# Cross attention: q's parts made by whole-width operations and crossed by three transfers; other fill products

## The edit

For pairs 2 to 7 of each group, the high part of q is made by one ScalarE operation over 128 partitions into slot 0 (before: two over 64), and the low part by one VectorE operation over 128 (before: two over 64). Three transfers then lay the halves where the score products want them (before: two): the high part of head 1 from slot 0 to slot 1, the low part of head 1 beside it, and, after both have landed, the low part of head 0 over the place in slot 0 that the first was read from. Pairs 0 and 1 stay as they were. At the start of the causal attention, fill products with 64 or 32 stationary columns over 256 moving columns of fp32, each into its own range of output partitions, take the place of some of the fills with 128 by 512: 10 old and 6 new where 16 old stood, and 4 old and 4 new where 10 old stood.

```diff
--- before.py
+++ after.py
@@ -196,6 +196,15 @@
     for _ in range(n):
         pe.matmul(bank[:].rearrange("p (a b) -> p a b", b=P), K["identr"][:],
                   K["identr"][:].unsqueeze(1).to_broadcast([P, GN // P, P]), start=True, stop=True)
+
+
+def keep_busy_in_columns(pe, bank, K, n, wide):
+
+    tables = K["const"]
+    for _ in range(n):
+        for c in range(0, P, wide):
+            pe.matmul(bank[c:c + wide, 0:2 * P], tables[:, C_ID:C_ID + wide], tables[:, C_ID:C_ID + 2 * P],
+                      start=True, stop=True)
 
 
 def part_high(act, out, psum, scale=None):
@@ -832,6 +841,10 @@
 
         own_rows = (slice(0, XD), slice(XD, P))
 
+        def q_moved(j):
+
+            return 32 + 48 * (j // 2)
+
         PT = (s["probs_placed_by_scalar"], s["probs_placed_by_vector"])
         ML = (s["k_low_moved_even"], s["k_low_moved_odd"])
         MQ, MK = (s["q_moved_even"], s["q_moved_odd"]), (s["k_moved_even"], s["k_moved_odd"])
@@ -852,10 +865,21 @@
                     for rows in own_rows:
                         sp.dma_start(klst[j % 2][rows, hp, :].bitcast(F32),
                                      kl[own_rows[hp], j % 2, :].bitcast(F32)).then_inc(ML[j % 2], 16)
-                sp.wait_ge(s["q_low"], j + 1)
-                for hp in range(2):
-                    sp.dma_start(qst[own_rows[1 - hp], j % 2, hp, :].bitcast(F32),
-                                 ql[own_rows[hp], :].bitcast(F32)).then_inc(MQ[j % 2], 16)
+                if j < 2:
+                    sp.wait_ge(s["q_low"], j + 1)
+                    for hp in range(2):
+                        sp.dma_start(qst[own_rows[1 - hp], j % 2, hp, :].bitcast(F32),
+                                     ql[own_rows[hp], :].bitcast(F32)).then_inc(MQ[j % 2], 16)
+                else:
+                    sp.wait_ge(s["q_high"], j + 1)
+                    sp.dma_start(qst[own_rows[0], j % 2, 1, :].bitcast(F32),
+                                 qst[own_rows[1], j % 2, 0, :].bitcast(F32)).then_inc(MQ[j % 2], 16)
+                    sp.wait_ge(s["q_low"], j + 1)
+                    sp.dma_start(qst[own_rows[1], j % 2, 1, :].bitcast(F32),
+                                 ql[own_rows[1], :].bitcast(F32)).then_inc(MQ[j % 2], 16)
+                    sp.wait_ge(MQ[j % 2], q_moved(j) - 16)
+                    sp.dma_start(qst[own_rows[1], j % 2, 0, :].bitcast(F32),
+                                 ql[own_rows[0], :].bitcast(F32)).then_inc(MQ[j % 2], 16)
 
         @block.gpsimd
         def _(pool):
@@ -890,7 +914,7 @@
                 u, hp = n // 2, n % 2
                 j, b = u // 2, u % 2
                 if b == 0 and hp == 0:
-                    pe.wait_ge(MQ[j % 2], 32 * (j // 2 + 1))
+                    pe.wait_ge(MQ[j % 2], q_moved(j))
                     pe.wait_ge(MK[j % 2], 64 * (j // 2 + 1))
                     pe.wait_ge(ML[j % 2], 64 * (j // 2 + 1))
                 if n >= 3:
@@ -1016,8 +1040,11 @@
                 if which == 0:
                     if j >= 2:
                         act.wait_ge(s["scores_ready"], 4 * (j - 1))
-                    for hp, r in enumerate(own_rows):
-                        ins = act.activation(qst[r, j % 2, hp, :], bank_of(j, which)[r, :], ACT.Copy)
+                    if j < 2:
+                        for hp, r in enumerate(own_rows):
+                            ins = act.activation(qst[r, j % 2, hp, :], bank_of(j, which)[r, :], ACT.Copy)
+                    else:
+                        ins = act.activation(qst[:, j % 2, 0, :], bank_of(j, which)[:], ACT.Copy)
                     ins.then_inc(s["q_high"], 1)
                 else:
                     if j:
@@ -1119,9 +1146,12 @@
                 if which == 0:
                     dve.wait_ge(s["q_high"], j + 1)
                     if j:
-                        dve.wait_ge(MQ[(j - 1) % 2], 32 * ((j - 1) // 2 + 1))
-                    for hp, r in enumerate(own_rows):
-                        ins = part_low(dve, ql[r, :], bank_of(j, which)[r, :], qst[r, j % 2, hp, :])
+                        dve.wait_ge(MQ[(j - 1) % 2], q_moved(j - 1))
+                    if j < 2:
+                        for hp, r in enumerate(own_rows):
+                            ins = part_low(dve, ql[r, :], bank_of(j, which)[r, :], qst[r, j % 2, hp, :])
+                    else:
+                        ins = part_low(dve, ql[:], bank_of(j, which)[:], qst[:, j % 2, 0, :])
                     ins.then_inc(s["q_low"], 1)
                 else:
                     dve.wait_ge(s["k_high"], j + 1)
@@ -1291,9 +1321,15 @@
 
         @block.tensor
         def _(pe):
-            keep_busy(pe, OB[1], K, 16)
+            keep_busy(pe, OB[1], K, 6)
+            keep_busy_in_columns(pe, OB[1], K, 2, P // 2)
+            keep_busy(pe, OB[1], K, 2)
+            keep_busy_in_columns(pe, OB[1], K, 1, P // 2)
+            keep_busy(pe, OB[1], K, 2)
             transposes_in(pe, xr, ident, TB, KD, s["y_normed"], s["y_turned"])
-            keep_busy(pe, OB[1], K, 10)
+            keep_busy(pe, OB[1], K, 2)
+            keep_busy_in_columns(pe, OB[1], K, 1, P // 4)
+            keep_busy(pe, OB[1], K, 2)
             pe.wait_ge(s["y_low"], KD)
 
             for t in range(GT):
```

## What the kernel has to compute

```python
x = x + _L0_attn_ref(_layernorm(x), ...)
x = x + _L0_xattn_ref(_layernorm(x), ctx_1024, ctx_1024, mask, Wq, Wk, Wv, Wo, 16)
x = x + _L0_ffn_ref(_layernorm(x), ...)
...
qh, kh, vh = proj_heads(q, Wq), proj_heads(k, Wk), proj_heads(v, Wv)    # 16 heads of 64
scores = jnp.einsum('bhqd,bhkd->bhqk', qh, kh) + attn_mask
probs = jax.nn.softmax(scores, axis=-1)
ctx = jnp.einsum('bhqk,bhkd->bhqd', probs, vh)
...
return jnp.einsum('bse,de->bsd', ctx, Wo)
```

## Baseline

| what | value |
|---|---|
| median of three runs | 1363.91 us |
| profiled execution, span | 1366.9 us |
| PE busy | 1235.4 us (90%) |
| DVE busy | 919.3 us (67%) |
| ACT busy | 667.5 us (49%) |
| transfers b_qst <- b_ql | 64, median 2.3 us from issue to landing |
| fill products, whole kernel | 184, 50.5 us of PE busy |

### Profiler output for the unedited kernel

One profiled execution on the slowest core, in us unless ns is written; L12 is line 12 of the kernel. 1 busy time (PEld: TensorE's weight loads), 2 busy tenths in 40 slices (PEclk: granted clock), 3 DMA queues, 4 the chain that ended last, 5 costly groups with the idle time before them and its releaser, 6 DMA issues. The chain is left out here.

```text
span 1366.9 us, 25049 instructions
## 1 busy us (share of the span) xinstructions
PE 1235.4 (90%) x8314; PEld 1094.1 (80%) x8314; DVE 919.3 (67%) x2895; ACT 667.5 (49%) x1471; POOL 307.2 (22%) x345
## 2 busy tenths in 40 slices
PE   5879998989999899889998989999896489999997
PEld 4669988957899797679988957899796468888886
DVE  6767767767576787567767766576776875555554
ACT  4636626663565475536627652565474322333232
POOL 2201005140000431300005140000430183333332
PEclk9999999999999999999999999999998589999999
DMA  6025400010551001025400010651701002222221
GB/s 254 1 64 134 112 17 1 1 63 1 128 137 46 17 1 63 1 63 135 113 17 1 2 62 1 140 132 40 292 1 35 9 15 40 40 39 34 38 39 24
DMA packets 45658, 80.35 MB, mean 59 GB/s; under 512 B 8448, under 2 KB 18176, under 8 KB 45024
## 3 DMA queue, kind: packets, MB, share of 16 engines
q1 hardware_dynamic: 37376, 69.19, 18.7%
q0 software_dynamic: 6720, 9.18, 4.1%
q10 hardware_dynamic: 1440, 0.39, 0.1%
HBM read 28.01 MB, written 8.78 MB: 27 GB/s over the span
## 5 line engine op out<-in xcount | busy, mean ns | idle before, releaser
L1051 ACT ACTIVATE b_pp<-b_pp,b_nm 128x256 f32<-128x256 f32 x256 | 116.0, 501 | 70.8 <-DVE b_nm L1089 69.9
L927 PEld LDWEIGHTS bank<-b_va,b_pt 128*128 128x128 f32 x1024 | 130.0, 194 | 4.6
L927 PE MATMUL bank<-b_va,b_pt 128*128 128x65 f32 x1024 | 130.5, 272 | 0.0
L1386 PE MATMUL bank<-c_v,c_pt 128*128 128x68 f32 x768 | 102.2, 269 | 4.2 <-DVE c_pt L1622 3.7
L1386 PEld LDWEIGHTS bank<-c_v,c_pt 128*128 128x128 f32 x768 | 97.2, 191 | 8.0 <-DVE c_pt L1622 7.2
L100 PE MATMUL bank<-e_up_low,e_xh 128*128 x210 | 90.6, 432 | 7.6 <-DVE e_xl L208 6.1
L1089 DVE CUSTOM_DVE_ANT_0 b_pp<-bank,mask 128x256 f32<-128x256 f32 x256 | 97.0, 418 | 0.0
L1924 ACT ACTIVATE e_th<-bank 128x512 f32<-128x512 f32 x35 | 21.0, 601 | 153.8 <-PE bank L102 153.8
L1810 POOL DMA_INDIRECT out<-e_ys,e_ids x35 | 56.4, 1612 | 146.4 <-DVE e_ys L2053 146.3
L1364 PE MATMUL bank<-c_kv,c_qv 128*128 128x128 f32 (+1 forms) x512 | 89.2, 298 | 0.0
L1289 POOL TENSOR_SCALAR c_qv<-c_rot,const 128x512 fp32r<-128x512 f32 x48 | 74.3, 1566 | 64.4 <-ACT c_rot L1502 64.4
(11 more groups left out here) (404 smaller groups left out, 3647.1 us busy)
## 6 DMA issues: line engine op xcount, KB each, us to landing
b_kst<-b_kh SPq DMA_DIRECT2D x128, 128.0 KB, 2.3
k_low_twice<-b_kl SPq DMA_DIRECT2D x128, 128.0 KB, 2.4
b_qst<-b_ql SPq DMA_DIRECT2D x64, 128.0 KB, 2.3
raw_up<-in_w SPq DMA_DIRECT2D x4, 768.0 KB, 10.1
raw_down<-in_w SPq DMA_DIRECT2D x4, 768.0 KB, 12.0
XN<-in_x SPq DMA_DIRECT2D x5, 512.0 KB, 3.3
context<-in_ctxT SPq DMA_DIRECT2D x4, 512.0 KB, 5.3
mask<-in_mask SPq DMA_DIRECT2D x4, 512.0 KB, 5.9
```

What stands on the lines that cost most here:

```text
L927: ins = pe.matmul(O2[u % 2][:, at:at + VW], pt[:, n % 2, kt * S + qt * P:kt * S + (qt + 1) * P], va[:, b * QT + kt, 2 * j + hp, :], start= ...
L1051: act.activation(pp[:, n % 3, qt, :], pp[:, n % 3, qt, :], ACT.Exp, bias=nm[:, n % 4, qt:qt + 1], scale=-1.0).then_inc(s["probs_exp"], 1)
L1386: ins = pe.matmul(OB[u % 2][:, at:at + AKV * AVW], pt[:, n % 4, i * P:(i + 1) * P], v[:, b * QT + kt].rearrange("p a b -> p (a b)"), start ...
```

## A guess before measuring

TensorE was taken as the limit, busy for all 10.00 us of the cross-attention stretch; engine savings and the added transfer counted nothing, fills gave 0 to 2 us less: 1363.0 us, range 1359.5 to 1368.0.

## On the chip

The edit cost 1.0% of the run time.

The changed kernel took 1378.99 us (median of four executions, 1370.88 to 1382.38), the kernel before 1363.76 us beside it: a ratio of 1.0105, 95% interval 1.0084 to 1.0125. It is slower by about 1%. The profiled execution was the shortest of the four, 1370.88 us with a span of 1369.1 us, so this one trace holds only part of the loss. The trace of the kernel before is of a long execution (span 1366.9 us, mean granted clock 0.961 against 0.966 here), so the two spans differ by 2.2 us only.

A forecast was written before the change was run, and what follows sets the result against it.

The forecast's parts named there:

- the engines' savings are worth nothing: Cross attention, pairs 2 to 7: 14 and 16.5 us less busy time on ScalarE and VectorE, credited as nothing, both having spare time.
- A pair is projected five heads ahead of its use, so this stays hidden too.: Cross attention: the added transfer in a row, some 2.3 us later q less about 1.3 us, costs nothing.
- The credit of about 1.3 us: Cross attention: q's parts are ready about 1.3 us sooner, set against 2.3 us for the added transfer.
- The price of a fall of the clock: Ahead of the projection behind the second fill set: one fall to the lower clock costs 1.6 us (5.50 against 3.90).
- the strongest way to slower: Shorter second fill set idles TensorE before the projection; two clock falls per group, about 1376 us; slower overall given 0.22.
- they can move the end: Causal attention's start: shorter fills save at most 0.2 us per group, perhaps about 1 us in group 1.
- The price of a narrow product: Fills: one fp32 product of 256 columns takes about 0.23 us, from four of 512 columns in 1.96 us.
- the first set: First set of fills in the causal attention: stays at about 3.7 us, or shortens if the narrow products overlap.
- The projection waits for the low parts: Behind the second fill set: low parts end at 456.31, old fills at 456.52, so at most 0.2 us gained per group.
- the forecast 1.9 us: Second set of fills: falls from 2.57 to about 1.9 us with products one after another.
- The lower clock at the first group's fills: Group 1's fills, 5.50 us partly at the lower clock: overlapping narrow products may give about 1 us.

## Looking back

### Why the prediction was wrong

The prediction was 1363.0 us, no measurable change; the kernel took 1378.99 us, 1.05% more (0.84 to 1.25%). Main cause: q's parts now cross the partitions by three transfers instead of two, the third issued only when the others have landed, and for the last of the eight pairs of heads in each of the four groups this third transfer lands after TensorE wants the scores. TensorE, which sets the end here, idles, and in the last group its clock falls to the lower level behind the idle time. Over the four groups the late start and the fall lost 7.9 us in one trace of the changed kernel and 8.8 us in another. With the last pair of each group alone put back to the old operations and two transfers, the whole change takes 1367.31 us instead of 1376.85 us, so that about two thirds of the loss is one pair in eight. The new fill products, by themselves 0.20% (0.08 to 0.32%), are the second cause.

**That the engines' savings are worth nothing was right.** VectorE lost 15.9 us of work and ScalarE 16.6 us. With the wide operations in pairs 2 to 6 alone and the old fills, where no wait arose ahead of the last pair, the kernel took 1364.59 us beside 1364.51 us before (0.00 to 0.24% more): TensorE fills that stretch without a gap, and the shorter work on the other engines gained nothing.

**The step that failed: "A pair is projected five heads ahead of its use, so this stays hidden too."** The distance was counted on TensorE, from the projection to the use. What sets q's readiness is the one queue that moves everything. Its transfers go out in program order: four of k's high part, which wait until an earlier pair's buffer is free, four of k's low part, then q's, at about 0.6 us of issue each. For the last pair of the second group of the kernel before, the last transfer of q went out at about 417.5 us and landed 2.3 us later, and the scores started at 421.51: 1.7 us to spare, not five heads. In the third group it was 1.6 us, and in the first and the last, where one issue took 1.5 us, 0.7 and 0.8 us.

The change makes the third transfer wait until the two before it have landed, 2.36 us behind the second in the trace of the second group. The last pair came 0.58 us late in that group, 0.95 us in the third, and 2.0 and 2.6 us in the first and the last, where four issues took about 3.75 us instead of 2.4 to 2.5. The Trainium skill, DMA: Bandwidth & Descriptors, section "Two DMAs through the same engine are not ordered", says that a transfer that depends on another has to be held back by the issuing engine until the first one's semaphore is full. The kernel does so, and the trace shows the third issue 2.36 us behind the second.

**The credit of about 1.3 us was nothing as well.** Against the 2.3 us of the added transfer the prediction set some 1.3 us by which q's parts are ready sooner. They are: in the second group q's low part was done 6.5 us ahead of the time at which TensorE came to the last pair, instead of 5.2. But it then stood behind k's transfers in the queue, and q's first transfer left 4.6 us ahead of that time in both kernels. So q landed about 2.2 us later there, and not 1 us, which the 1.7 us to spare would have covered.

The earlier pairs had more room, 2.7 to 5.5 us in the trace before and still 0.6 to 3.1 us in that of the change, because TensorE also had projections of the next pairs to do among their heads: every two heads took 5.00 us there, and 3.62 us in the last two such steps ahead of the last pair, which have none. When the same three transfers were kept with the old fills and only the order in the queue was changed for the last pair, q's first two ahead of k's low part, the waits of the second and the third group vanished (0.58 and 0.45 us were left in the first and the last), and the time was within its uncertainty of before (+0.09%, -0.09 to +0.27%); in the old order the same work cost 0.41%.

**The price of a fall of the clock was about right, its place was not.** The prediction named as the strongest way to slower a clock that falls ahead of the projection, behind the shortened second set of fills, at 1.6 us for each fall, 1376 us in all. No trace shows one there: TensorE idles for 0.42 us ahead of that projection and the clock stays up. In the trace of the changed kernel the fall came behind the last pair's wait in the last group, where the stretch to the output projection took 14.39 us instead of 12.76, and in another execution 15.82. The 1376 us lie near the measured time by luck: they come by another road.

**The fills: right that they can move the end, wrong in size and sign.** The price of a narrow product was read from a row of four records of an fp32 product of 512 columns in 1.96 us, taken for four products. The same line's 64 records belong to 32 products: an fp32 product leaves two records here, so the row was two products, and one of 256 columns is about 0.49 us by that row, not 0.23; in the changed kernel its two records start 0.21 us apart, about 0.43 us in all. The second error went the other way: the narrow products of a set do overlap. Four 64-column products took 1.02 us and four 32-column ones 0.57 us, where 0.43 us each would make 1.7. The Trainium skill, TensorE: Matmul & The Clock Gate, section "Part 3: Packing small matmuls — row/col tiling", says that products in separate column groups run side by side; the trace agrees, with starts of such records 6 ns apart. By these prices the first set would be about 3.6 us, ten wide ones at 0.234 and three pairs at 0.43; it took 4.38. The remaining 0.75 us, over four changes between wide and narrow, was in no term of the sum: two wide ones between narrow ones took 0.66 instead of 0.47 us. So the first set is 0.64 us longer (4.38 instead of 3.74), where the prediction left it at about 3.7. The projection waits for the low parts, as the prediction said, but those now come later too: it came 0.47 us later in each group without a fall of the clock, 1.9 us for four, and with the fills alone changed the kernel took 2.3 us more. The second set did take the forecast 1.9 us (1.94), but by luck, as narrow products that overlap made up for a doubled price and for the changes. The lower clock at the first group's fills, from which the prediction hoped for 1 us, differs from execution to execution: that stretch took 8.54 us before, and 7.57 and 9.08 us in two traces of the changed kernel.

**What stays open.** The parts alone cost 0.41% (0.28 to 0.55) and 0.20% (0.08 to 0.32); together 1.05% (0.84 to 1.25) and 0.89% (0.64 to 1.14) were measured in two series. The first is clearly more than the sum of 0.61%, the second not clearly. In a profiled execution of 1378.45 us the wait (5.7 us), the fall behind it (3.1 us) and the fills (1.9 us) make 10.7 us, more than the 9.7 us by which its span exceeded that of before, but the falls of the clock elsewhere differ from execution to execution: the stretch from the start of the cross attention to pair 2, for one, took 32.8 and 32.9 us in two groups of one trace of the changed kernel, with the clock at its lower level for a while, and about 31.3 us in the other two; in the trace before it took 32.8 or 32.9 us in all four. Whether the two parts together bring about more such falls than each does was not isolated. Nor is it shown when idle time brings a fall: 1.85 us ahead of the last pair of the first group brought none, 2.43 us in the last group did, and 1.83 us did there with the old fills.

### What to carry to other kernels

The slack of a transfer is read at the landing, not at the instruction that makes its data: list what stands ahead of it in its queue, what each of those waits for, and compare the landing with the use, for the last iteration above all, where the work that hid the others has run out. A transfer that has to wait for another costs a full landing time, here 2.4 us for 128 KB; it belongs where the queue has something else to issue meanwhile. Data that is ready sooner gains nothing while it stands in a queue behind others. An idle gap on TensorE can be paid twice, once as the wait and once at the lower clock behind it, as in the last group here (2.43 and 1.6 us).

### What the hardware showed

- Operations from PSUM took as long over 64 partitions as over 128: 592 and 597 ns on ScalarE, 688 and 692 ns on VectorE. So half as many operations took about half the engine's time; no run here shows a gain from it, as TensorE was what was waited for.
- Four issues of the transfer queue took 2.4 to 2.5 us as a rule and up to 4.1 us where one of them was long. Ahead of the last pair, one issue took 1.3 to 2.2 us instead of 0.6 in the first and the last group of all eight traces, and in neither of the other two groups. What causes it was not tried.
- Fills that alternate between 128 columns and 64 cost 4.38 us where their own prices give 3.6 us. TensorE's 0.42 us of idle time ahead of the projection, with the new fills, was followed by no fall of the clock in any trace.
